# Layer 2 as 2x2-pixel blocks on even and odd column planes, with low halves made by accumulating transfers

## Chip, cores and metric

The kernel runs on one core of a Trainium2 chip. The metric is the device time of one execution in microseconds (us), lower is better. The kernel before took 244.48 us (median of three runs, 244.34 to 244.93).

## The reference

The input x is 16 images of 32 channels and 48 x 48 pixels. Each of two layers normalises x by group and adds a convolution to it:

```python
x = x + _L0_conv_ref(_gn(x), L0_conv_weight, L0_conv_bias)   # 9x9, weights made of Gaussians, zero padding, bias
x = x + _L1_conv_ref(_gn(x), L1_conv_weight)                 # 5x5, circular on a reflect-padded image
```

`_gn` subtracts the mean and divides by the standard deviation of each group of two channels of one image. Both convolutions go from 32 to 32 channels.

## The kernel before

x stays in SBUF as X. The 128 partitions are 4 neighbouring image rows times 32 channels, and the free axis runs over 8 pairs of images, 12 blocks of 4 rows, 2 images and 48 columns. A **pair** (two images) is the unit of layer 2, a **quad** (two pairs) that of layer 1; quads are counted 0 to 3, pairs 0 to 7.

Both layers use a fast convolution along the row blocks: sums of neighbouring blocks (**streams**) are convolved one by one, and sums of the products give the outputs. Layer 1 makes 8 streams of 384 columns for a quad; each needs 9 column taps. Layer 2 makes 4 streams of 416 columns (48 with padding to 52) for a pair; each needs 5 taps and gives 384 outputs. Streams are fp32 and are split into a high and a low fp16 half, and so are the weights; a product is the sum of three parts (high x high weights, low x high weights, high x low weights), so a layer-1 stream is 27 matmuls (L1425, `conv1`) and a layer-2 stream 15 (L1442, `conv2`).

What each engine does, in the order that is written out by hand for it:

- VectorE (DVE, `first_quad` to `last_steps`): streams (`streams1_near`, `streams1_ends`, `streams1_wide`, L660 to L726; `streams2`, L740 to L743), low halves as stream minus high half (`low_half`, L733), and outputs: `middle1`/`middle2` (L756, L757, L779, L780), `rows1`/`rows2` (L766, L785), `end1`/`end2` (L773, L791). `small_stats` (L625 to L644) is one block of nine small instructions that makes the scale of a normalisation; it waits in its middle for ScalarE's square root (`standard_deviation`, L1065).
- ScalarE (ACT): channel sums (`channel_sums`, L1059, two passes an image), normalisation (`normalise1`, L1092; `normalise2`, L1105), high halves (`high_half`, L1115), and the first product of each three (`read_m1`, L1126, `read_m2`, L1132).
- TensorE (PE): quad 0, quad 1, pairs 0 and 1, quad 2, pairs 2 and 3, quad 3, pairs 4 to 7. Small matmuls between streams reduce the channel sums (`stats`, L1375) and make the mean weight of layer 2 (`weight_mean`, L1397, after stream 3 of quad 1). They wait for the sums and hold up all matmuls behind them.
- SyncE (SP) issues loads and stores, and for each pair `shift` (L392 to L397): six transfers that write a copy of the pair moved by one row into Z, from which `normalise2` makes the padded P2. P2 and Z have two buffers each.
- POOL clears pads and normalises one image; it issues no transfer.

Engines meet through semaphores; an instruction that waits holds all behind it on its engine. The last pair is stored in parts, by SP and by ACT, as its outputs end.

Of the kernel before, what the change touches and what calls it, by code (L numbers as in the profile page):

```python
# [37 lines left out]
P = 128  # L38
# [7 lines left out]
ROW = IMG * W  # L46
PAIR = T * ROW
GROUPS = 16
N_GROUP = (C // GROUPS) * H * W
K1, K2 = 9, 5  # L50
PAD1 = 4

NT = PAD1 + 1
KB1, KB2 = 3, 2
NE = KB1 * RB
NW2 = KB2 * RB
OUTN = 384
M1, M2 = 6, 3
TILES1, TILES2 = T // M1, T // M2
W2 = W + 4  # L60
ROW2 = IMG * W2
S2N = TILES2 * ROW2

ROWS1 = M1 + 2
NT1 = 2 * TILES1
S1 = (1, 2, 7, 0, 5, 6, 3, 4)
S2 = (1, 2, 0, 3)
# [20 lines left out]
OUT_FACTORS = (1 / 2, -1 / 2, 1.0, -1.0)  # L88
# [8 lines left out]
JUNK = C * KB2 * RB * K2 // 2  # L97
# [11 lines left out]
ZDMA = 6  # L109
# [3 lines left out]
BANKS1 = ((0, 1, 2, 3, 4, 0, 6, 5), (1, 0, 2, 3, 4, 1, 0, 5), (1, 0, 2, 3, 4, 1, 0, 5), (0, 1, 2, 3, 4, 0, 1, 5))  # L113

LAST_BANK = 3
HALF2 = OUTN // 2
BANKS2 = ((6, 2, 3, 0), (1, 4, 5, 6)) * 3 + ((2, 3, 0, 1), (4, 5, 6, 2))
# [30 lines left out]
def build(nc, x, w0, bias, w1, tables, out):  # L148
    with ExitStack() as ctx:
# [10 lines left out]
        NZ, NPAD = (T + 1) * ROW, (T + 1) * ROW2  # L160
        work = sb("work", [P, 6 * K1 * P])
        Z = [work[:, b * NZ:(b + 1) * NZ] for b in range(2)]
        P2 = [work[:, 2 * NZ + b * NPAD:2 * NZ + (b + 1) * NPAD] for b in range(2)]
        S2AT = 2 * NZ + 2 * NPAD
        s32_2 = work[:, S2AT:S2AT + 4 * S2N].rearrange("p (i e) -> p i e", e=S2N)
# [6 lines left out]
        hi = {1: sb("hi1", [P, 8, OUTN], F16), 2: sb("hi2", [P, 4, S2N], F16)}  # L172
        lo = {1: sb("lo1", [P, 8, OUTN], F16), 2: sb("lo2", [P, 4, S2N], F16)}

        whl = sb("whl", [P, 2, 8, K1 * P], F16)
        wh = {1: whl[:, 0, :, :], 2: sb("wh2", [P, 4, K2 * P], F16)}
        wl = {1: whl[:, 1, :, :], 2: sb("wl2", [P, 4, K2 * P], F16)}
        mb = {c: sb(f"mb{c}", [P, OUTN]) for c in (1, 2)}
        ps = {c: sb(f"ps{c}", [P, OUTN]) for c in (1, 2)}
        pd = {c: sb(f"pd{c}", [P, OUTN]) for c in (1, 2)}  # L180
# [39 lines left out]
        stage = sb("stage", [P, C, NW2 * K2])  # L220
        g2t = sb("g2t", [P, 4, K2, P])
# [19 lines left out]
        stored = sem("stored")  # L241
# [18 lines left out]
        parts_done = sem("parts_done")  # L260
        s_done = {c: sem(f"s{c}_done") for c in (1, 2)}
# [3 lines left out]
        lo_done = {c: sem(f"lo{c}_done") for c in (1, 2)}  # L265
# [10 lines left out]
        ends2_ready = sem("ends2_ready")  # L276
# [6 lines left out]
        def image(n, i):  # L283
            return pair(n).rearrange("p (t m x) -> p t m x", t=T, m=IMG)[:, :, i, :]
# [45 lines left out]

# [30 lines left out]
        def block2(b):  # L361
            e0 = (KB2 - 1 - b) * RB
            return stage[:, :, :].rearrange("p o (e j) -> p j e o", j=K2)[:, :, e0:e0 + RB, :]

        def w2_at(i):
            return g2t[:, i, :, :].rearrange("p j (e o) -> p j e o", o=C)

        def flat2(v):
            return v.rearrange("p j e -> p (j e)")

        PADDED2 = ((1, 1 + W, 1, 0, W, 1), (0, W2, W2 - 1, 1, 3, 1), (W + 1, W + 3, 1, W - 2, W - 4, -1))

# [10 lines left out]
        def _(sp):  # L383
# [3 lines left out]
            def shift(n):  # L387
                zf, src = Z[n % 2], pair(n)
                sp.wait_ge(out_done[1], 20 * (n // 2 + 1))
                wait(sp, norm_done[2], IMG * (n - 1))  # L390
                done = z_loaded[n % 2]
                sp.dma_start(zf[C:P, 0:PAIR], src[0:P - C, :]).then_inc(done, 16)  # L392
                sp.dma_start(zf[0:C, ROW:ROW + PAIR], src[P - C:P, :]).then_inc(done, 16)
                ends = ((0, 0, 1), (1, T, H - 2), (2, T, H - 3), (3, T, 2))
                for k, t, r in ends:
                    kr, tr = r % RB, r // RB
                    sp.dma_start(zf[k * C:(k + 1) * C, t * ROW:(t + 1) * ROW],  # L397
                                 src[kr * C:(kr + 1) * C, tr * ROW:(tr + 1) * ROW]).then_inc(done, 16)
# [8 lines left out]
            def store(n):  # L407
                sp.wait_ge(out_done[2], 5 * (n + 1))
                sp.dma_start(dram_pair(out, n), pair(n)).then_inc(stored, 16)

# [3 lines left out]
            sp.dma_start(stage[:, :, :], w1).then_inc(stage_loaded, 16)  # L414
# [5 lines left out]
            for qd in range(NQ):  # L420
                shift(2 * qd)
                shift(2 * qd + 1)
                if qd > 0:
                    store(2 * qd - 2)
                    store(2 * qd - 1)
            store(NP - 2)

            sp.wait_ge(out_done[2], 5 * NP - 1)
            sp.dma_start(tile_rows(dram_pair(out, NP - 1))[:, :, 0:2 * ROW], tile_rows(pair(NP - 1))[:, :, 0:2 * ROW]).then_inc(stored, 16)
            sp.wait_ge(stored, 16 * (NP + 2))  # L430
# [3 lines left out]
        def _(dve):  # L434
# [148 lines left out]
            def low_layer2():  # L583
                dve.wait_ge(sums2_ready, 2)
                dve.wait_ge(ends2_ready, 2)
                for k, i in enumerate(S2):
                    dve.wait_ge(wh2_done, k + 1)
                    stt(wl[2][:, i, :], flat2(g2t[:, i, :, :]), wsc[:, 0:1], wh[2][:, i, :], ALU.mult,
                        ALU.subtract).then_inc(wl2_done, 1)
# [72 lines left out]
            def first_stream2():  # L662
# [3 lines left out]
                for h in range(2):  # L666
                    at = slice(h * TILES1, (h + 1) * TILES1)
                    by_image = gsc[1][:, h * IMG:(h + 1) * IMG].unsqueeze(1).unsqueeze(3).to_broadcast([P, TILES1, IMG, W])
                    ins = tt(by_image1(s32_1[:, 2, :])[:, at, :, :], by_image1(banks[:, NEAR_BANK[2], 0:OUTN])[:, at, :, :], by_image, ALU.mult)
# [16 lines left out]

            def stream1(qd, i):
                wait(dve, hi_done[1], 8 * qd)
                wait(dve, lo_done[1], 8 * qd)
# [19 lines left out]
            def end_part1(qd, i):  # L709
                wait(dve, hi_done[1], 8 * qd)  # L710
                wait(dve, lo_done[1], 8 * qd)
# [16 lines left out]
            def low_half(c, n, k):  # L728
                i = (order1(n) if c == 1 else S2)[k]
                per = 8 if c == 1 else 4  # L730
                dve.wait_ge(hi_done[c], per * n + k + 1)
                src = s32_1[:, i, :] if c == 1 else s32_2[:, i, :]
                tt(lo[c][:, i, :], src, hi[c][:, i, :], ALU.subtract).then_inc(lo_done[c], 1)  # L733

            def streams2(n):

                dve.wait_ge(norm_done[2], IMG * (n + 1))
                wait(dve, hi_done[2], 4 * n)
                wait(dve, lo_done[2], 4 * n)
# [8 lines left out]
            def product2(n, k):  # L748
                return banks[:, BANKS2[n][k], 0:OUTN]

            def middle1(qd, g):
# [4 lines left out]
                stt(ps[1][:, :], product1(qd, k), f, mb[1][:, :], ALU.mult, ALU.add).then_inc(mid_done[1], 1)  # L756
                stt(pd[1][:, :], product1(qd, k), -f, mb[1][:, :], ALU.mult, ALU.add).then_inc(mid_done[1], 1)  # L757

            def rows1(qd, g):
                for which, src, factors in ((0, ps, EVEN_ROWS), (1, pd, ODD_ROWS)):  # L760
                    dve.wait_ge(mid_done[1], 6 * qd + 2 * g + which + 1)
                    for i in range(3):
# [3 lines left out]
                        stt(out1(qd, k), tiled1(src[1][:, :]), factors[g][i], out1(qd, k), ALU.mult, ALU.add).then_inc(out_done[1], 1)  # L766
# [803 lines left out]
```

## Time and profile before

| | us |
|---|---|
| median of the runs | 244.48 |
| span of the profiled execution, first to last instruction | 242.7 |
| TensorE matmul busy | 232.7 (96%), 1447 matmuls |
| VectorE busy | 212.9 (88%) |
| ScalarE busy | 155.7 (64%) |
| POOL busy | 4.4 (2%) |

The page gives no time of the profiled execution other than its span; the 1.8 us between it and the median stand for what lies around the span. Busy is the time in which an engine has an instruction running. An engine may be full in one stage and wait in another, so the stages are read one by one.

### The profile page before, as it was taken

To read this page: it belongs to the slowest core of one execution; us is meant where nothing else is said; L and a number is where in the kernel's file an instruction comes from. 1 tells how busy PE (TensorE), PEld (TensorE's weight loads), DVE (VectorE), ACT (ScalarE), POOL (GpSimd) and SP (SyncE) were. 2 spreads that over 40 slices of the span, in tenths; PEclk is the share of its full clock that TensorE was granted. 3 is DMA by queue.
4 is the path that set the end of the run, shared out by engine and by line. 5 is a ranking of instruction groups with operands and counts; after the bars stand their busy time and mean duration, and the time that the engine had idled before them with its cause. 6 is when DMAs were issued, how large, how long until landed. Compare 5 with 4: busy or idle time off the path is not lost.

```text
span 242.7 us, 4170 instructions
## 1 busy us (share of the span) xinstructions
PE 232.7 (96%) x1447; PEld 144.7 (60%) x1447; DVE 212.9 (88%) x463; ACT 155.7 (64%) x333; POOL 4.4 (2%) x12
## 2 busy tenths in 40 slices
PE   5699999899999999999999999999999999999995
PEld 5467666555566665555666665556666665655554
DVE  4989999699999999999989998999997359978943
ACT  5888898999399567999537592537358003569210
POOL 1000000050000000000000000000000000000000
DMA  6980022220015000003412000063020001521123
GB/s 207 379 332 4 6 72 54 69 64 0 3 41 167 7 1 0 0 3 101 136 75 97 0 4 0 12 185 115 1 100 0 0 0 46 163 101 55 48 97 97
DMA packets 8709, 17.24 MB, mean 71 GB/s; under 512 B 3312, under 2 KB 5616, under 8 KB 8688
## 3 DMA queue, kind: packets, MB, share of 16 engines
q1 hardware_dynamic: 7712, 16.64, 20.9%
q10 hardware_dynamic: 976, 0.34, 0.5%
q8 instruction: 11, 0.18, 0.3%
q14 instruction: 10, 0.08, 0.1%
HBM read 5.57 MB, written 4.72 MB: 42 GB/s over the span
## 4 chain that ended last, share of the span: by engine, by line
PE 71%; DVE 16%; ACT 6%; issue 3%; DMA 2%; ACTq 0%; DVEq 0%
PE banks L1425 34%; PE banks L1442 33%; DVE X L766 4%; PE banks L1389 3%; ACT junk L1059 3%; DVE lo L733 2%; DMA tab<-in_tables 2%; DVE whl L563 2%; PE banks L1501 1%; DVE work L558 1%; DVE s L703 1%; DVE partU L719 1%; ACT hi L1115 1%; PE banks L1375 1%; DVE s L706 1%
## 5 line engine op out<-in xcount | busy, mean ns | idle before, releaser
L1425 PE MATMUL banks<-hi,whl 128*128 128x360 f16 (+4 forms) x576 | 99.1, 320 | 1.4 <-ACT hi L1115 1.2
L1425 PEld LDWEIGHTS banks<-hi,whl 128*128 128x128 f16 x576 | 56.0, 99 | 35.7 <-issue 1.7
L1425 PE MATMUL banks<-lo,whl 128*128 128x376 f16 (+4 forms) x288 | 51.6, 320 | 0.5 <-DVE lo L733 0.5
L1059 ACT ACTIVATE junk<-X 128x576 bf16<-128x576 f32 x58 | 39.5, 681 | 2.1 <-DVE X L766 0.5
L1425 PEld LDWEIGHTS banks<-lo,whl 128*128 128x128 f16 x288 | 28.0, 98 | 17.9 <-DVE lo L733 1.1
L1442 PE MATMUL banks<-lo,wh 128*128 128x384 f16 (+1 forms) x165 | 31.8, 323 | 0.0
L1442 PE MATMUL banks<-hi,wh 128*128 128x384 f16 (+1 forms) x165 | 31.8, 323 | 0.0
L1442 PE MATMUL banks<-hi,wl 128*128 128x384 f16 (+1 forms) x165 | 31.8, 323 | 0.0
L1115 ACT CAST hi<-work 128x416 f16<-128x416 f32 x32 | 16.6, 536 | 19.9 <-PE banks L1442 14.1
L1115 ACT CAST hi<-s 128x384 f16<-128x384 f32 x32 | 15.3, 508 | 17.9 <-DVE s L700 12.2
L1105 ACT ACTIVATE work<-work,gof,gsc 128x26 f32<-128x26 f32 (+1 forms) x48 | 23.3, 576 | 3.6 <-DVE gof L644 3.6
L1442 PEld LDWEIGHTS banks<-hi,wl 128*128 128x128 f16 x165 | 16.0, 97 | 10.5
L1442 PEld LDWEIGHTS banks<-lo,wh 128*128 128x128 f16 x165 | 16.0, 97 | 10.5
L1442 PEld LDWEIGHTS banks<-hi,wh 128*128 128x128 f16 x165 | 16.0, 98 | 10.4
L733 DVE TENSOR_TENSOR lo<-work,hi 128x416 f16<-128x416 f32 x32 | 17.4, 586 | 1.6 <-ACT hi L1115 1.5
L766 DVE SCALAR_TENSOR_TENSOR X<-pd,X 128x384 f32<-128x384 f32 x36 | 18.1, 560 | 0.0
L766 DVE SCALAR_TENSOR_TENSOR X<-ps,X 128x384 f32<-128x384 f32 x36 | 18.1, 560 | 0.0
L1092 ACT ACTIVATE P<-X,gof,gsc 128x336 f32<-128x336 f32 x30 | 17.7, 654 | 0.5 <-DVE gof L644 0.5
L733 DVE TENSOR_TENSOR lo<-s,hi 128x384 f16<-128x384 f32 x32 | 16.5, 553 | 0.4
L756 DVE SCALAR_TENSOR_TENSOR ps<-banks,mb 128x384 f32<-128x384 f32 x12 | 6.7, 556 | 8.2 <-PE banks L1425 7.6
L1126 ACT ACTIVATE mb<-banks,bias 128x384 f32<-128x384 f32 x12 | 6.9, 571 | 8.2 <-PE banks L1425 8.2
L1059 ACT ACTIVATION_READ_ACCUMULATOR junk<-X 128x1 f32 x58 | 10.8, 187 | 0.0
(138 smaller groups left out, 231.7 us busy)
## 6 DMA issues: line engine op xcount, KB each, us to landing
X<-in_x SPq DMA_DIRECT2D x8, 576.0 KB, 9.6
out<-X SPq DMA_DIRECT2D x7, 576.0 KB, 3.0
work<-X SPq DMA_DIRECT2D x8, 432.0 KB, 3.8
whl<-work SPq DMA_DIRECT2D x24, 64.0 KB, 2.0
work<-X SPq DMA_DIRECT2D x8, 144.0 KB, 3.6
stage<-in_w SPq DMA_DIRECT2D x1, 640.0 KB, 7.6
work<-X SPq DMA_DIRECT2D x32, 12.0 KB, 2.3
out<-X SPq DMA_DIRECT2D x1, 384.0 KB, 2.6
```

The source lines that it names most:

```text
L563: tt(made_taps(wl, i), weight1(i), made_taps(wh, i), ALU.subtract).then_inc(wl1_done, 1)
L733: tt(lo[c][:, i, :], src, hi[c][:, i, :], ALU.subtract).then_inc(lo_done[c], 1)
L756: stt(ps[1][:, :], product1(qd, k), f, mb[1][:, :], ALU.mult, ALU.add).then_inc(mid_done[1], 1)
L766: stt(out1(qd, k), tiled1(src[1][:, :]), factors[g][i], out1(qd, k), ALU.mult, ALU.add).then_inc(out_done[1], 1)
L1059: nc.scalar.activation(waste, image(n, m), function, accum_out=sums[c][:, col:col + 1]).then_inc(sums_done[c], 1)
L1092: ins = nc.scalar.activation(dst, src, ACT.Identity, bias=gof[1][:, i:i + 1], scale=gsc[1][:, i:i + 1])
L1105: ins = nc.scalar.activation(dst[:, :, d0:d1_:ds_], src[:, :, s0:s1:ss], ACT.Identity, bias=gof[2][:, i:i + 1], scale=gsc[2][:, i:i + 1])
L1115: nc.scalar.copy(hi[c][:, i, :], src).then_inc(hi_done[c], 1)
L1126: nc.scalar.activation(mb[1][:, :], src, ACT.Identity, bias=bias_c[1 if g == 0 else 2][:, 0:1], scale=FIRST1[g]).then_inc(m_read[1], 1)
L1389: ins = nc.tensor.matmul(dst, factor, out1(0, row), start=(step == 0), stop=(step == len(terms) - 1))
L1425: ins = nc.tensor.matmul(dst[:, :, o0:o1], w[1][:, i, t * P:(t + 1) * P], src[:, :, o0 + dx:o1 + dx], start=(first and part == 0 and t == ...
L1442: ins = nc.tensor.matmul(dst, wbuf[2][:, i, j * P:(j + 1) * P], src[:, rows, t:t + W], start=(part == 0 and t == 0), stop=(part == 2 and t ...
```

## The change

Layer 2 now takes blocks of 2 x 2 pixels: x is stored as an even and an odd column plane of 24 columns, a partition is 2 rows x 2 columns x 32 channels after `shift`, and a pair has 6 streams (of 312 columns, 288 outputs) with 3 column taps each, in 4 output rows of blocks instead of 3. Its weights are laid out by the host, and six combinations are made on VectorE. Layer 1 keeps its streams, but a tap that moves by an odd number of columns reads the other plane and becomes two matmuls of half the columns (13 matmuls in a part instead of 9).

Low halves, for layer 2 and for quads 1 to 3 of layer 1, leave VectorE: ScalarE writes the high half and then minus the stream in fp16 into the low buffer, and POOL issues a transfer that adds the fp32 stream to it. The part with the low half comes last among the three. Outputs of layer 2 no longer go into X: `prefill` stores layer 1's result to the output, and `store` on POOL's queue adds a pair's 576 KB to it.

`shift` issues 14 transfers a pair. P2 has one buffer. On TensorE the order is quad 0, quad 1, pairs 0 and 1, quad 2, pair 2, quad 3, pairs 3 to 7, and `share_banks` gives out the banks by age.

```diff
-M1, M2 = 6, 3
+M1, M2 = 6, 4
+PE_ORDER = (("quad", 0), ("quad", 1), ("pair", 0), ("pair", 1), ("quad", 2), ("pair", 2), ("quad", 3),
+            ("pair", 3), ("pair", 4), ("pair", 5), ("pair", 6), ("pair", 7))
+STATS_AFTER = {("quad", 1, 4): (2, 0), ("quad", 1, 6): (1, 2), ("quad", 2, 0): (1, 3), ("quad", 2, 2): (2, 1),
+               ("quad", 3, 0): (2, 2), ("pair", 4, 2): (2, 3)}
...
             for qd in range(NQ):
                 shift(2 * qd)
+                prefill(2 * qd)
+                prefill(2 * qd + 1)
                 shift(2 * qd + 1)
...
+                stt(alpha2.rearrange("p h (u y) -> p h u y", y=ROW2), rows_of_two(P2, 1), -4.0, rows_of_two(P2, 2),
+                    ALU.mult, ALU.add).then_inc(parts2_done, 1)
+                tt(delta2, halves[:, :, ROW2:U2 * ROW2], halves[:, :, 0:T * ROW2], ALU.subtract).then_inc(parts2_done, 1)
+                tt(s32_2[:, 0, :], alpha2[:, 0, :], alpha2[:, 1, :], ALU.add).then_inc(s_done[2], 1)
+                tt(s32_2[:, 1, :], alpha2[:, 0, :], alpha2[:, 1, :], ALU.subtract).then_inc(s_done[2], 1)
...
+            def high_two1(n, g):
+                at = two1(g)
+                act.wait_ge(s_done[1], 8 * n + 2 * g + 2)
+                act.wait_ge(conv_mm[1], 8 * (n - 1) + 2 * g + 2)
+                nc.scalar.copy(hi[1][:, at, :], s32_1[:, at, :]).then_inc(hi_done[1], 2)
+                nc.scalar.mul(lo[1][:, at, :], s32_1[:, at, :], -1.0).then_inc(negative1_done, 1)
...
+            def lows1(qd, gs):
+                for g in gs:
+                    at = two1(g)
+                    pool.wait_ge(negative1_done, 4 * (qd - 1) + g + 1)
+                    pool.dma_start(lo[1][:, at, :], s32_1[:, at, :], accum_op=ALU.add).then_inc(lo1_landed[g], 16)
...
+            def store(n):
+                pool.wait_ge(prefilled[n], 64)
+                pool.wait_ge(out_done[2], 6 * (n + 1))
+                pool.dma_start(dram_pair(out, n), u2[n % 2], accum_op=ALU.add).then_inc(stored[n % 2], 16)
```

`high_two` and `lows2` do the same for two streams of a pair at a time, `highs2` for all six. VectorE's order after the change, from quad 1 on, is: weights of layer 2, outputs of quad 1 and `streams2(0)`, `streams2(1)` between them, then `streams1_near(2)`, the rest of quad 2's streams with `out2(0)` (two `middle2`, `rows2`, two `end2`) between, `out2(1)`; then outputs of quad 2, `streams2(2)`, quad 3's streams with `out2(2)`; `streams2(3)`, outputs of quad 3 with `streams2(4)` between; at last four plain sums, `out2(3)`, `streams2(5)`, `small_stats`, `streams2(6)`, `out2(4)`, `streams2(7)`, `out2(5)`, `out2(6)`, `out2(7)`. ScalarE's order, where it is cut most:

```diff
             normalise2(0)
-            high_halves(2, 0, range(4))
+            highs2(0)
             read_m1(1, 1)
             standard_deviation(1, 2)
             normalise2(1)
             read_m1(1, 2)
-            read_m2(0)
-            normalise1(2, range(2))
-            high_halves(2, 1, range(2))
-            normalise1(2, range(2, 4))
...
+            highs2(1)
+            normalise1(2, range(4))
+            read_m2(0, 0)
+            high_two1(2, 0)
+            channel_sums(1, 3, range(1))
+            read_m2(0, 1)
+            channel_sums(1, 3, range(1, 2))
+            read_m2(1, 0)
+            high_two1(2, 1)
+            channel_sums(1, 3, range(2, 4))
```

## Rows read from the trace of the kernel before

**Rows 1.** Windows of core 0 by stage: bounds, length, busy (instructions) by engine, clock, DMA, GB/s.

```profile
58.50:92.44 33.94, 33.60 (x217) 20.86 (x215) 32.90 (x70) 23.88 (x51) 0.00 (x0) 1.00 0.14 39
...
112.27:146.40 34.13, 34.13 (x222) 21.41 (x220) 32.64 (x77) 23.17 (x53) 0.00 (x0) 1.00 0.23 73
...
220.04:240.07 20.03, 19.99 (x136) 12.63 (x134) 14.05 (x29) 6.73 (x13) 0.00 (x0) 1.00 0.20 77
```

**Rows 2.** The chain that ended last, in order of time: start us, us, what.

```profile
43.06 0.78 ACT junk L1059 x2
...
88.20 4.25 PE banks L1425 x27
...
92.44 19.82 PE banks L1442 x120
...
210.25 29.80 PE banks L1442 x195
```

**Rows 3.** Timeline of VectorE, 55 to 204 us: start us, us, instruction, count.

```profile
55.52 1.03 DVE L694 TENSOR_TENSOR s<-partU 128x384 f32<-128x384 f32 x2
...
59.27 0.95 DVE L678 TENSOR_TENSOR partA<-P 128x768 f32<-128x768 f32 x1
...
61.00 1.49 DVE L766 SCALAR_TENSOR_TENSOR X<-ps,X 128x384 f32<-128x384 f32 x3
...
76.26 0.15 DVE L572 TENSOR_SCALAR wclamp<-banks 128x1 f32<-128x1 f32 x1
...
84.63 0.16 DVE L625 COPY mom<-banks 128x8 f32<-128x8 f32 x1
...
86.65 3.27 DVE L588 SCALAR_TENSOR_TENSOR wl<-g2t,wsc,wh 128x640 f16<-128x640 f32 x4
...
89.84 0.58 DVE L740 TENSOR_TENSOR work<-work 128x416 f32<-128x416 f32 x1
...
103.57 0.61 DVE L779 SCALAR_TENSOR_TENSOR ps<-banks,osc,mb 128x384 f32<-128x384 f32 x1
...
107.70 1.03 DVE L694 TENSOR_TENSOR s<-partU 128x384 f32<-128x384 f32 x2
...
202.59 1.49 DVE L766 SCALAR_TENSOR_TENSOR X<-pd,X 128x384 f32<-128x384 f32 x3
```

**Rows 4.** ScalarE's instructions by form: busy us, mean ns of one, idle before.

```profile
L1115 ACT CAST hi<-s 128x384 f16<-128x384 f32 x32 | 15.3, 508 | 17.9 <-DVE s L700 12.2 <-DVE s L706 5.7
...
L1142 ACT CAST whl<-work 128x640 f16<-128x640 f32 x5 | 3.6, 721 | 0.2
...
L1105 ACT ACTIVATE work<-work,gof,gsc 128x624 f32<-128x624 f32 x16 | 14.6, 911 | 3.6 <-DVE gof L644 3.6
L1105 ACT ACTIVATE work<-work,gof,gsc 128x26 f32<-128x26 f32 x32 | 11.1, 408 | 0.0
```

**Rows 5.** Timeline of ScalarE around 102 us.

```profile
101.77 2.34 ACT L1092 ACTIVATE P<-X,gof,gsc 128x336 f32<-128x336 f32 x4
```

**Rows 6.** Timeline of SyncE's queue, 70 to 75 us.

```profile
70.68 0.59 SPq L392 DMA_DIRECT2D work<-X  x1
...
71.95 2.89 SPq L397 DMA_DIRECT2D work<-X  x4
```

**Rows 7.** Issues of transfers on the page: count, KB each, us from issue to landing.

```profile
X<-in_x SPq DMA_DIRECT2D x8, 576.0 KB, 9.6
...
out<-X SPq DMA_DIRECT2D x7, 576.0 KB, 3.0
...
work<-X SPq DMA_DIRECT2D x8, 432.0 KB, 3.8
...
whl<-work SPq DMA_DIRECT2D x24, 64.0 KB, 2.0
```

**Rows 8.** Timeline of TensorE around 74 us.

```profile
74.46 0.28 PE L1397 MATMUL banks<-wabs,ones 128*128 128x1 f32 x2
```

**Rows 9.** Longest waits of the span: us in total, times, longest us.

```profile
PE banks L1425 <- ACT hi L1115: 1.2, 2, 0.9
```

More of the change, by code:

```diff
@@ L260, in build @@
         parts_done = sem("parts_done")
+        parts2_done = sem("parts2_done")
+        negative_done = sem("negative_done")
+        lo2_landed = [sem(f"lo2_landed{g}") for g in range(3)]
         s_done = {c: sem(f"s{c}_done") for c in (1, 2)}
@@ L421, in _ @@
                 shift(2 * qd)
+                prefill(2 * qd)
+                prefill(2 * qd + 1)
                 shift(2 * qd + 1)
[L423 to L430, printed above, removed]
+            for b in range(2):
+                sp.wait_ge(stored[b], 16 * NQ)
         @block.vector
@@ new lines, in high_two, with highs2 @@
+            def high_two(n, g):
+                at, b = slice(2 * g, 2 * g + 2), n % 2
+                act.wait_ge(s_done[2], 5 * n + (2, 4, 5)[g])
+                wait(act, conv_mm[2], NS2 * (n - 2) + 2 * g + 2)
+                nc.scalar.copy(hi[2][:, b, at, :], s32_2[:, at, :]).then_inc(hi_done[2], 1)
+                nc.scalar.mul(lo[2][:, b, at, :], s32_2[:, at, :], -1.0).then_inc(negative_done, 1)
+            def highs2(n):
+                for g in range(3):
+                    high_two(n, g)
@@ L1422, in conv1 @@
                         dx = t - PAD1
-                        o0, o1 = max(0, -dx), W - max(0, dx)
-                        src = xbuf[1][:, i, :].rearrange("p (r x) -> p r x", x=W)
-                        ins = nc.tensor.matmul(dst[:, :, o0:o1], w[1][:, i, t * P:(t + 1) * P], src[:, :, o0 + dx:o1 + dx],
-                                               start=(first and part == 0 and t == taps[0]),
-                                               stop=(last and part == 2 and t == taps[-1]))
+                        weights = w[1][:, i, t * P:(t + 1) * P]
@@ new lines, in conv1 @@
+                        begins, ends = first and part == order[0] and t == taps[0], last and part == order[-1] and t == taps[-1]
+                        if dx % 2 == 0:
+                            o0, o1 = max(0, -dx // 2), HW - max(0, dx // 2)
+                            src = xbuf[1][:, i, :].rearrange("p (r x) -> p r x", x=HW)
+                            ins = nc.tensor.matmul(dst.rearrange("p h q r x -> p (h q r) x")[:, :, o0:o1], weights,
+                                                   src[:, :, o0 + dx // 2:o1 + dx // 2], start=begins, stop=ends)
+                        else:
+                            src = by_plane1(xbuf[1][:, i, :])
+                            for q in range(2):
+                                e = (dx + q - (1 - q)) // 2
+                                o0, o1 = max(0, -e), HW - max(0, e)
+                                ins = nc.tensor.matmul(dst[:, :, q, :, o0:o1], weights, src[:, :, 1 - q, :, o0 + e:o1 + e],
+                                                       start=False, stop=ends and q == 1)
@@ L1435, in conv2 @@
                     if part == 0:
-                        pe.wait_ge(hi_done[2], 4 * n + k + 1)
-                    if part == 1:
-                        pe.wait_ge(lo_done[2], 4 * n + k + 1)
-                    src = xbuf[2][:, i, :].rearrange("p (r x) -> p r x", x=W2)
-                    for t in range(K2):
-                        j = K2 - 1 - t
-                        ins = nc.tensor.matmul(dst, wbuf[2][:, i, j * P:(j + 1) * P], src[:, rows, t:t + W],
-                                               start=(part == 0 and t == 0), stop=(part == 2 and t == K2 - 1))
+                        pe.wait_ge(hi_done[2], 3 * n + g + 1)
@@ L1444, in conv2 @@
+                    if part == 2:
+                        pe.wait_ge(lo2_landed[g], 16 * (n + 1))
+                    src = xbuf[2][:, b, k, :].rearrange("p (r x) -> p r x", x=HW2)
+                    for a in range(B2):
+                        ins = nc.tensor.matmul(dst, wbuf[2][:, k, a * P:(a + 1) * P], src[:, :, a:a + HW],
+                                               start=(part == 0 and a == 0), stop=(part == 2 and a == B2 - 1))
                 ins.then_inc(conv_mm[2], 1)
```

675 lines of the change are left out of this document (346 added, 329 removed).

## The prediction

> **What bounds the kernel now.** First the windows by stage [rows 1]. From 92.44 us on TensorE is busy all the time (34.13 of 34.13, 19.99 of 20.03) at a granted clock of 1.00. VectorE is nearly as full up to the end of quad 2 (32.90 of 33.94, 32.64 of 34.13) and loose only at the end (14.05 of 20.03). Then the chain of waits [rows 2]: after quad 1 it is matmuls behind matmuls. So TensorE sets the time, VectorE stands right behind it, and time saved on TensorE counts only as far as the written orders of VectorE and ScalarE deliver streams earlier. The timelines [rows 3 to 5] tell at which time they deliver now.
>
> **TensorE's work.** 27 layer-1 matmuls take 4.25 us, 120 of 384 columns 19.82 us, so 0.165 each; in the last row of [rows 2] 165 of 384 and 30 of 192 columns take 29.80 us, which leaves 29.80 - 27.26 = 2.54 us for the 30, 0.085 each. So a column costs 0.080/192 us = 0.42 ns and a matmul 0.005 us beside it. Layer 2 goes from 465 x 0.165 + 30 x 0.085 = 79 us to 8 x 6 x 9 = 432 matmuls of 288 columns at 0.125 us = 54 us. Layer 1 keeps its columns and gains 4 matmuls in each of 96 parts: 384 x 0.005 = 1.8 us. Net: -23.6 us; a pair takes 6.75 us and a layer-1 stream 4.31.
>
> **VectorE's work** [rows 3]. One instruction of 384 elements lasts 0.56 us, of 768 0.95, so 1.02 ns an element; three in a row take 1.49, so 0.47 for each that follows. With a scale read from memory it is 0.06 more (0.61). A pair cost 4 streams and 4 low halves at 0.50, middles, rows and ends 2 x 0.53 + 3 x 0.47 + 2 x 0.53: 7.5 us. It will cost streams of 624, 1248, 4 x 312 and 624 elements (4.35), four middles (1.7), four rows (1.5) and two ends (0.85) of 288: 8.4 us. That is +7 us for eight pairs, against 24 low halves of layer 1 that go: -11.2. The weights (six sums of 384, lows of 1536 and 768) cost about what they did. So VectorE loses 4 of its 212.9 us: **TensorE is relieved, VectorE is not**.
>
> **ScalarE's work** [rows 4]: 0.51 us for a cast of 384 and 0.72 for 640, 0.83 ns an element, some 0.1 less in a row. Two layer-1 streams now take two casts of 768 (1.46 us), a pair six of 624 (3.65, four of 416 before). `normalise2` is two passes of 676 (0.86 in a row), two small ones (0.35) and a wait on itself, estimated at 0.2: 2.6 us. `normalise1` stays at 2 x 2.34 us [rows 5], a pass of `channel_sums` at 0.8 [rows 2].
>
> **SP's and POOL's queues.** SP takes 0.59 us for an issue and 0.72 for a small one [rows 6]. `shift` goes from 4.1 us to 6 x 0.6 + 8 x 0.72 = 9.4, and 8 prefills (4.8) stand between two shifts. In the middle this is covered by VectorE and ScalarE; in the tail it comes in below. POOL was idle. A store on it stands ahead of later low halves, but each `out2` ends before those are made (quad 2: `out2(0)` 126.5, low halves behind it 134), so it holds none up. P2's single buffer costs nothing either: `normalise2(n+1)` starts after `streams2(n)` has read it in the order of ScalarE anyway. An accumulating transfer is shown nowhere before. Its bounds are the 64 KB copy (2.0 us) and the loads under full traffic (9.6); I take 3.8, the row of 432 KB inside SBUF, nearest to its 312 to 384 KB, and for the last store 4.0, a little over the plain 3.0 as it reads the output too [rows 7]. The Trainium skill (DMA: Bandwidth & Descriptors, Anatomy of one DMA) gives 2.0 us plus bytes over 436 GB/s for transfers issued by GpSimd, an estimate of 2.9 us; by it the sum would be about 1.5 us lower. The 3.8 us of the row stand against it here.
>
> **The sum, as times on the trace's clock.** (1) Quad 1. Its first two streams stand at 56.55 as before [rows 3]; high halves by 57.3, minus halves by 58.05, landed at 61.9. The matmuls with high halves last until 60.2, then TensorE waits 1.7. It ends stream 3 at 76.2, so the weight mean comes at 76.3 instead of 74.46 [rows 8]. VectorE, without 8 low halves, is there at 72.5 and waits: it goes on at 76.3, where it was before (76.26). The 3.8 us saved there are lost.
>
> (2) `streams2(0)` then starts at 89.6 (89.84 before) and is whole at 94.0. `highs2(0)` (3.65) keeps ScalarE until 96.7 with a read; only then comes the square root that `small_stats(1,2)` waits for on VectorE: 2.1 us of wait. The block otherwise takes 2.0 (84.63 to 86.65). `streams2(1)` starts at 101.6 and ends at 106.0, `highs2(1)` at 108.2. Only behind it stands `normalise1` of quad 2 (4.7): 112.9. VectorE waits 5.9 us for it in `streams1_near(2)`, whose streams are there at 115.9 instead of 108.7 [rows 3]. Queued behind that wait are the outputs of quad 1 and of pair 0. Quad 2 starts at 116.7; it started at 112.27.
>
> (3) After quad 2's first stream (122.6, with 1.6 of wait for its low half) stands `stats(1,3)`. Two of the four `channel_sums(1,3)` are behind `high_two1(2,1)`, which needs end streams (123.3): they end at 128.0. TensorE waits 5.5 us, and all matmuls with it. `stats(2,1)` costs another 1.2. Quad 2 ends at 138.15 + 5 x 4.31 = 159.7, against 146.4: **13.3 us late**.
>
> (4) From there only one pair instead of two stands before quad 3: 166.4. A wait of 4.3 on VectorE (a `read_m2` behind `channel_sums`) uses up most of the slack; quad 3 ends at 201.7. VectorE's chain over `streams2(3)`, square root, outputs and `streams2(4)` gives the last output of quad 3 at 209.5, against 204.08 [rows 3]: 49.8 us after quad 2 instead of 57.7, **7.9 won back**.
>
> (5) The tail is a chain on VectorE: sums 2.7, `out2(3)` 4.1, `streams2(5)` 4.4, statistics behind `highs2(5)` 3.4, `normalise2(6)` 2.6, `streams2(6)` 4.4, `out2(4)` 4.1: 235.3. SP is as late: 9.4 + 4.8 + 9.4 + 2.3 for landing after 209.5 is 235.4. `normalise2(7)` 238.2, `streams2(7)` 242.6, three `out2` 254.9, store 258.9. Pair 7's last low half lands at 248.6, its matmuls end at 249.6, covered by `out2`. The tail takes 49.4 instead of 38.6 us: **10.8 lost**.
>
> Together 13.3 - 7.9 + 10.8 = +16.2: a span of 258.9 and, with the 1.8 us around it, **260.7 us**. With transfers at 2.0 us it is 257, at 9.6 about 276 (5.8 each at the head and the store, some 4 in between). Waits that I count in series and that overlap in part may take up to 8 off, so this case alone reaches from 252 to 276.
>
> **Rivals.** (a) The orders fit better than I lay them: VectorE never waits for ScalarE. Then its work bounds: 76.3 + 144 (busy from there to the end, layer 2's +7 and 16 low halves less) + store 4 + 1.8 = 226 us, over the 223 that TensorE would need (242.7 - 23.6 + 1.8 for the later store + 1.8). For it speaks that VectorE hardly waits now; against it that three waits of (2) and (3) follow from the order on ScalarE. It decides if quad 2 is normalised by 107 us; 18% for any gain, between 226 and 243.
>
> (b) TensorE's clock falls. In every window it is granted 1.00, and no wait of TensorE after 20 us exceeds 0.9 us [rows 9], so no row shows it after 5.5. If the streams after (3) ran at half speed for two streams, they would cost 8.6 more: 269 us, 10%. The Trainium skill (TensorE: Matmul & The Clock Gate, What's actually happening) has the clock go from 2.4 to 1.2 GHz in idle stretches; it speaks against this change, and the trace cannot say whether these suffice.
>
> (c) Transfers on POOL's queue take 9.6 us: 276, 7%. (d) The change doesn't do what it says, as halves of matmuls cost as much as whole ones: 3 quads x 96 x 0.08 = +23, 284 us; the 192-column matmuls at 0.085 speak against it: 2%. (e) Gain and loss cancel: 3%.
>
> **Chances.** Forecast 60%, (a) 18%, (b) 10%, (c) 7%, (d) 2%, (e) 3%. Within 0.3% of 244.48 counts as no change, about what a measurement of this kernel can tell: slower 0.79, same 0.03, faster 0.18. The range of 8 in 10 is 240 to 276: it leaves out most of (a) and all beyond (c).
>
> **What would show it.** Right: TensorE's rows have gaps, one of about 5 us before `stats(1,3)` with ScalarE's sums as releaser; VectorE waits for `normalise1` near 107 us; busy 209 us on VectorE and 209 on TensorE; a last stretch with VectorE full and TensorE waiting. Wrong: TensorE full beyond 115 us as now, low halves that land in 2 us or less, or quad 2 starting at or before 112 us.

## Result and profile after

The changed kernel takes **284.63 us** (median of four runs, 282.84 to 285.42) against 244.50 us for the kernel before in the same session: ratio **1.163**, 95% interval 1.159 to 1.167. The forecast of a loss holds; the size, 260.7 us in a range of 240 to 276, does not. The profiled execution took 282.84 us and has a span of 281.0, so 1.8 us lie around it, as before. It is the fastest of its kernel's four (that of e1 below is the slowest of its four, 277.54 us against 273.31 to 274.03), so spans and medians do not differ by quite the same amounts.

First the windows by stage of the kernel after, with the columns of [rows 1]: the end of quad 1, pairs 0 and 1, quad 2, quad 3, and the tail in two pieces.

```profile
58.00:94.40 36.40, 35.27 (x321) 27.75 (x319) 30.72 (x66) 22.00 (x44) 3.98 (x4) 1.00 0.47 90
94.40:128.10 33.70, 20.04 (x109) 12.29 (x109) 25.18 (x54) 24.34 (x47) 7.28 (x9) 0.75 0.38 54
128.10:162.40 34.30, 34.30 (x315) 27.36 (x314) 25.55 (x63) 22.54 (x46) 5.96 (x7) 1.00 0.68 120
...
169.70:212.50 42.80, 36.31 (x316) 28.44 (x315) 29.07 (x62) 25.31 (x47) 8.96 (x10) 0.92 0.64 109
212.50:252.90 40.40, 26.51 (x174) 18.09 (x172) 24.96 (x55) 18.02 (x33) 6.86 (x8) 0.82 0.62 114
252.90:272.70 19.80, 15.68 (x99) 10.66 (x99) 16.92 (x37) 7.11 (x12) 4.30 (x5) 0.77 0.59 85
```

TensorE, hardly idle before, now works 20.04 of 33.70 us in pairs 0 and 1 and 26.51 of 40.40 in the first piece of the tail. VectorE is not full there either (25.18, 24.96). The granted clock, 1.00 in every window before, is 0.75 to 0.92 in the four windows in which TensorE waits most. It is made of stretches at 1.00 and at 0.50 (2.4 and 1.2 GHz), of which these are two:

```profile
99.00:101.00 2.00, 2.00 (x10) 1.26 (x9) 2.00 (x5) 1.87 (x4) 0.00 (x0) 0.50 0.86 93
...
181.20:183.20 2.00, 2.00 (x11) 1.34 (x9) 1.89 (x4) 0.00 (x0) 0.91 (x1) 0.50 1.21 225
```

Who waits for whom stands in the waits of the kernel after: total us, times, longest us. They answer to [rows 9], where TensorE's longest wait behind a high half was 0.9.

```profile
DVE arg L811 <- ACT work L1156: 13.1, 2, 10.5
...
PE banks L1545 <- DVE pd L868: 10.0, 3, 5.0
PE banks L1545 <- DMA lo<-w2f: 8.6, 2, 5.6
PE banks L1545 <- ACT mb L1195: 8.0, 2, 5.6
PE banks L1465 <- ACT junk L1103: 6.5, 1, 6.5
DVE partU L724 <- ACT P L1136: 5.9, 1, 5.9
DVE wclamp L638 <- PE banks L1487: 4.6, 1, 4.6
PE banks L1545 <- DVE pd L843: 3.0, 1, 3.0
```

"PE banks <- DVE pd" and "<- ACT mb" are products that wait until VectorE's `middle1`/`middle2` (L843, L868) or ScalarE's `read_m2` (L1195) have read an older product out of the same bank. "PE banks L1465 <- ACT junk" is `stats(2,2)` behind `channel_sums(2,2)`. The 10.5 us of VectorE are `streams2(7)` waiting for `normalise2(7)`, and 5.9 is the wait for `normalise1(2)`. TensorE's timeline has the waits of pairs 0 and 1 and the one for `stats(2,2)`, each in brackets with its releaser:

```profile
98.27 0.86 PE L1545 MATMUL banks<-lo,wh 128*128 128x288 f16 x3 [2.99 <-DMA lo<-w2f]
...
107.98 0.55 PE L1545 MATMUL banks<-hi,wh 128*128 128x288 f16 x3 [3.00 <-DVE pd L843]
...
114.30 0.55 PE L1545 MATMUL banks<-hi,wh 128*128 128x288 f16 x3 [2.35 <-ACT mb L1195]
...
120.64 0.90 PE L1545 MATMUL banks<-hi,wh 128*128 128x288 f16 x3 [4.97 <-DVE pd L868]
...
180.61 0.60 PE L1465 MATMUL banks<-sums,tab 128*128 128x8 f32 x2 [6.49 <-ACT junk L1103]
```

The chain that ended last was matmuls behind matmuls in [rows 2]. In the tail after, it runs through SyncE's queue (start us, us, what; L449 to L456 are `shift`, L463 `prefill`, L1150 `normalise2`).

```profile
214.06 2.44 DVE X L852 x5
216.51 0.50 SPq L449
217.06 0.59 SPq L450
...
225.32 0.61 SPq L463
...
230.12 1.57 SPq L463
231.74 1.64 SPq L463
233.48 1.81 SPq L449
235.33 1.62 SPq L450
...
240.53 9.75 issue
250.28 1.81 ACT work L1150 x2
...
258.30 11.08 PE banks L1545 x72
```

An issue of `shift(6)` takes 0.59 us, as in [rows 6]. The prefills take 8.06 us for eight, and those of `shift(7)` behind them up to 1.81 each, 13.5 us for fourteen, the last at 245.8. ScalarE stands idle for 9.75 us ahead of `normalise2(7)`. The profile names no releaser there ("issue"); by the program it is the landing of `shift(7)`, and e1 tests that.

The transfers on the page, to be held against [rows 7]: count, KB each, us from issue to landing.

```profile
out<-X SPq DMA_DIRECT2D x32, 144.0 KB, 3.7
out<-work POOLq DMA_DIRECT2D x8, 576.0 KB, 6.3
lo<-w2f POOLq DMA_DIRECT2D x24, 156.0 KB, 3.7
lo<-s POOLq DMA_DIRECT2D x12, 192.0 KB, 4.4
```

### The profile page after: what moved, and what is told of

Read it like the earlier page. It is cut to its first block and busy times, and to the rows that moved or that the text cites. A ratio compares the mean times of both kernels' runs of the same rounds, so it can differ in the third digit from the quotient of the medians.

```text
span 281.0 us, 4982 instructions
## 1 busy us (share of the span) xinstructions
PE 226.0 (80%) x1768; PEld 169.0 (60%) x1768; DVE 208.3 (74%) x456; ACT 174.5 (62%) x337; POOL 43.4 (15%) x54
## 5 line engine op out<-in xcount | busy, mean ns | idle before, releaser
L1522 PE MATMUL banks<-hi,whl 128*128 128x368 f16 (+2 forms) x320 | 90.1, 323 | 0.5 <-ACT hi L1162 0.5
L1529 PE MATMUL banks<-hi,whl 128*128 128x184 f16 (+2 forms) x512 | 76.1, 247 | 1.0 <-DMA whl<-work 1.0
L1529 PEld LDWEIGHTS banks<-hi,whl 128*128 128x128 f16 x512 | 49.0, 99 | 18.3 <-DMA whl<-work 1.3
L1522 PE MATMUL banks<-lo,whl 128*128 128x368 f16 (+2 forms) x160 | 47.2, 321 | 1.7 <-DMA lo<-s 1.1
L1545 PE MATMUL banks<-hi,wh 128*128 128x288 f16 x144 | 30.7, 329 | 22.0 <-DVE pd L868 10.0
L1529 PE MATMUL banks<-lo,whl 128*128 128x184 f16 (+2 forms) x256 | 37.7, 245 | 0.0
L1545 PE MATMUL banks<-lo,wh 128*128 128x288 f16 x144 | 30.8, 330 | 8.6 <-DMA lo<-w2f 8.6
L1545 PEld LDWEIGHTS banks<-hi,wh 128*128 128x128 f16 x144 | 14.7, 109 | 31.3 <-DVE pd L868 11.4
L1417 POOL DMA_DIRECT2D lo<-w2f x24 | 20.5, 854 | 83.3 <-ACT lo L1178 83.3
L1522 PEld LDWEIGHTS banks<-hi,whl 128*128 128x128 f16 x320 | 31.1, 100 | 3.2 <-issue 0.8
L1177 ACT CAST hi<-w2f 128x624 f16<-128x624 f32 x24 | 16.8, 701 | 25.6 <-DVE w2f L823 25.6
L1545 PE MATMUL banks<-hi,wl 128*128 128x288 f16 x144 | 30.4, 326 | 0.0
L1150 ACT ACTIVATE work<-work,gof,gsc 128x676 f32<-128x676 f32 x16 | 14.4, 948 | 13.9 <-issue 9.8
```

Of the source, the lines that this page charges most:

```text
L1150: nc.scalar.activation(dst[:, :, m, :], src, ACT.Identity, bias=gof[2][:, i:i + 1], scale=gsc[2][:, i:i + 1]).then_inc(norm_done[2], 1)
L1177: nc.scalar.copy(hi[2][:, b, at, :], s32_2[:, at, :]).then_inc(hi_done[2], 1)
L1417: pool.dma_start(lo[2][:, b, at, :], s32_2[:, at, :], accum_op=ALU.add).then_inc(lo2_landed[g], 16)
L1522: ins = nc.tensor.matmul(dst.rearrange("p h q r x -> p (h q r) x")[:, :, o0:o1], weights, src[:, :, o0 + dx // 2:o1 + dx // 2], start=begi ...
L1529: ins = nc.tensor.matmul(dst[:, :, q, :, o0:o1], weights, src[:, :, 1 - q, :, o0 + e:o1 + e], start=False, stop=ends and q == 1)
L1545: ins = nc.tensor.matmul(dst, wbuf[2][:, k, a * P:(a + 1) * P], src[:, :, a:a + HW], start=(part == 0 and a == 0), stop=(part == 2 and a = ...
```

## Experiments

Each kernel was timed beside the kernel before; ratios are to that one, differences in us to the changed kernel's 284.63 unless another is named.

**e1: prefills behind both shifts.**

```diff
                 shift(2 * qd)
+                shift(2 * qd + 1)
                 prefill(2 * qd)
                 prefill(2 * qd + 1)
-                shift(2 * qd + 1)
```

> Edit: on SyncE's queue the eight prefills of a quad stand behind both of its shifts instead of between them; nothing else changes. Theory A (SyncE's queue sets the tail: shift(7) is issued behind eight prefills that take 8.1 us, and its own issues stretch to 13.5 us beside their bytes): shift(7) is issued from 225.3 to about 234, normalise2(7) starts at about 240.5 instead of 250.3, VectorE's wait of 10.5 us ahead of streams2(7) shrinks below 1, TensorE's wait of 5.6 us in pair 6 goes with it, and the time falls by 9 to 10 us, to about 275. Rival (the tail is set by VectorE's outputs and TensorE's banks anyhow): the wait moves and the time falls by less than 3 us. Rival (the stores then wait for the prefills): no change, with POOL's stores released by transfers into out.

274.02 us, ratio 1.120 (1.118 to 1.122): 10.6 us less. ScalarE's timeline of this run has `normalise2(7)` at

```profile
241.78 1.79 ACT L1150 ACTIVATE work<-work,gof,gsc 128x676 f32<-128x676 f32 x2
```

which is 23.9 us after the last output of quad 3 (217.85) instead of 33.8 (216.51 to 250.28). VectorE waits 0.8 us there instead of 10.5. Theory A holds: the order on SyncE's queue alone cost 10 us. One part was off: TensorE's long wait in pair 6 went from 5.6 to 4.0 us and now ends with a `middle2`, instead of going altogether. VectorE also waits 2.98 us in this trace, inside `streams2(7)`, for low halves to land.

**e2: stats(2,2) later.**

```diff
-               ("quad", 3, 0): (2, 2), ("pair", 4, 2): (2, 3)}
+               ("quad", 3, 2): (2, 2), ("pair", 4, 2): (2, 3)}
```

> Edit: TensorE takes stats(2,2) behind the third product of quad 3 instead of behind the first. Theory B (the forgotten wait: TensorE stands 6.49 us for channel_sums(2,2) with seven products of quad 3 queued behind it): that wait goes, quad 3 ends 6.5 to 8 us earlier on TensorE, VectorE's waits of 2.06 and 4.78 us ahead of middle1(3,1) and middle1(3,2) go, VectorE's own order then sets the outputs of quad 3 at about 210 instead of 216.5, and the time falls by about 6 us, to 278. Rival (small_stats(2,2) comes later and everything on VectorE behind it too): the time stays within 2 us.

278.69 us, ratio 1.139 (1.136 to 1.141): 5.9 us less. On TensorE's timeline the matmul of the statistics follows its stream with no wait, and the outputs of quad 3 end at 212.0.

```profile
182.78 0.28 PE L1465 MATMUL banks<-sums,tab 128*128 128x8 f32 x2
```

Theory B holds. Of the 6.2 us by which TensorE ends quad 3 earlier (206.3 instead of 212.5) the outputs keep 4.5: VectorE's order is next in line.

**e3: normalise1(2) ahead of highs2(1).**

```diff
             read_m1(1, 2)
+            normalise1(2, range(4))
             highs2(1)
-            normalise1(2, range(4))
```

> Edit: on ScalarE normalise1(2) goes ahead of highs2(1). Theory C (order on ScalarE holds VectorE 5.88 us, and through middle2(0,0) and the banks it holds TensorE in pair 1): ScalarE is idle from 101 to 105.5 waiting for streams2(1), and normalise1(2) takes 4.6 us, so it fits there; VectorE's wait of 5.88 goes, TensorE's waits of 2.35 and 4.97 us in pair 1 shrink, quad 2 starts at about 122 instead of 128.1, and the time falls by about 5 us, to 279. Rival (pair 1 waits for the high halves of its own streams instead, or the later statistics absorb the gain): less than 2 us.

279.64 us, ratio 1.143 (1.138 to 1.147): 5.0 us less. Its timeline on ScalarE (first two lines) and on VectorE:

```profile
100.93 4.58 ACT L1136 ACTIVATE P<-X,gof,gsc 128x336 f32<-128x336 f32 x8
105.59 0.71 ACT L1177 CAST hi<-w2f 128x624 f16<-128x624 f32 x1
```

```profile
107.91 0.95 DVE L724 TENSOR_TENSOR partU<-P 128x768 f32<-128x768 f32 x1
```

`normalise1(2)` fits into ScalarE's gap and `highs2(1)` starts where it did before (105.5). VectorE begins quad 2's streams at 107.91 instead of 113.80, TensorE's waits of 2.35 and 4.97 us in pair 1 become 1.50 and 2.02, and quad 2 starts at 123.1 instead of 128.1. Theory C holds.

**e4: layer 1's low halves back on VectorE.** For layer 1 this undoes the second half of the change's title. Layer 2's low halves stay with the transfers; no run takes those back.

```diff
-                nc.scalar.mul(lo[1][:, at, :], s32_1[:, at, :], -1.0).then_inc(negative1_done, 1)
...
+                low_halves(1, range(2))
...
-            lows1(1, range(4))
```

> Edit: the low halves of layer 1's streams in quads 1 to 3 are made on VectorE again, 24 subtractions at the places where the kernel before has them, and ScalarE's twelve negations and the twelve accumulating transfers go. Theory D (the transfers are hidden but for 1.1 us in quad 1, and the subtractions cost VectorE 24 x 0.54 = 13 us, of which its waits before the weight mean, normalise1(2) and middle1(3,2) cover more than half): slower by about 4 us, to 288 (0 to +8). Rival (the transfers' landing times of about 4 us and the negations on ScalarE are what makes the changed kernel slow): faster by 4 us or more.

287.85 us, ratio 1.178 (1.175 to 1.181): 3.2 us more. The source view has the subtractions (32 with those of quad 0):

```profile
L800 DVE TENSOR_TENSOR lo<-s,hi x32: 550/552/559, 18.9 to 191.1; 128x384 f16<-128x384 f32 x32
```

24 of them make 13.2 us of VectorE work, of which 3.2 reach the end, net of what ScalarE and POOL are spared. Theory D holds: the transfers for layer 1 are worth having, and the loss comes from elsewhere. Whether those of layer 2 are, behind which TensorE waits 8.6 us in two waits, is not shown.

**e6 and e8: does the granted clock cost anything?** Both put small fp32 matmuls into TensorE's waits, results unused.

```diff
+            def filling(n):
+                if n > 0:
+                    pe.wait_ge(stat_read, newest[0])
+                for _ in range(n):
+                    nc.tensor.matmul(banks[:, 7, P:2 * P], group_t, group_t, start=True, stop=True)
...
             def layer2(n, k):
                 bank = BANKS2[n][k]
+                filling(FILL.get((n, k), 0))
```

> Edit: the changed kernel, with small matmuls (128 columns, 0.11 us each at full clock, results unused, in a corner of the statistics bank) ahead of nine of TensorE's long waits: 20 in pair 0 before the low halves, 20 before its last product, 14 and 36 in pair 1, 48 before stats(2,2), 40 and 16 in pair 5, 40 and 14 in pair 6; each batch is shorter than the wait that it stands in. Nothing else changes. Theory E (TensorE's granted clock falls to one half after it has stood idle, and the half-clock matmuls behind the waits of pair 1, of stats(2,2) and of pair 6 are on the path): the granted clock stays at 1.00 in most of the stretches that now show 0.5, and the time falls by 3 to 6 us, to about 280. Rival (half-clock matmuls run where TensorE would wait anyhow): the clock rises and the time stays within 1 us. Rival (the small matmuls do not hold the clock): neither changes.

286.11 us, ratio 1.170 (1.168 to 1.172), at a mean clock of 0.992: 1.5 us more. The test is spoilt by its dose, as TensorE's timeline shows: 20 small matmuls stand as 40 entries of 0.12 us, longer together than the wait of 3.0 that they stand in, and 40 as 80.

```profile
95.20 4.71 PE L1599 MATMUL banks<-tab 128*128 128x128 f32 x40
...
230.41 9.19 PE L1599 MATMUL banks<-tab 128*128 128x128 f32 x80
```

> Edit: as e6_clock_fill, with about half as many small matmuls in each wait. In e6 the trace has two passes of 0.11 us for each of them, so that its batches (4.7 us ahead of pair 0's low halves, 9.2 us in pair 5) were longer than the waits of 3.0 and 5.6 us and held up the products behind them; here the batches are 11 and 11 in pair 0, 8 and 17 in pair 1, 25 before stats(2,2), 21 and 8 in pair 5, 21 and 8 in pair 6 (0.22 us each, so 2.4 us in a wait of 3.0 and 4.6 in one of 5.6). Theory E (the half clock is on the path): granted clock above 0.97 and 3 to 6 us faster than the changed kernel, about 280. Rival (the half-clock matmuls run where TensorE would soon wait again for VectorE, ScalarE or a landing): the clock rises as much and the time stays within 1.5 us of 284.6.

280.19 us, ratio 1.145 (1.138 to 1.153): 4.4 us less, by the intervals known to about 2 us (3.5 between the spans), at a mean clock of 0.983. Its windows, for the bounds of pairs 0 and 1, quad 3 and the tail's first piece:

```profile
94.40:128.10 33.70, 25.29 (x204) 20.73 (x203) 25.17 (x55) 24.34 (x46) 7.15 (x8) 1.00 0.37 54
...
169.70:212.50 42.80, 41.89 (x378) 34.30 (x376) 30.38 (x65) 25.33 (x47) 8.96 (x10) 1.00 0.63 109
212.50:252.90 40.40, 33.58 (x269) 27.57 (x268) 25.62 (x55) 19.10 (x35) 6.87 (x8) 0.98 0.62 115
```

Theory E holds in size and not everywhere in place. Pairs 0 and 1 now run at 1.00 instead of 0.75, and quad 2 still starts at 128.3: there the half-clock matmuls only ran into the next bank's wait. The gain comes behind `stats(2,2)` (outputs of quad 3 at 215.2, 1.3 us earlier) and in the tail (last output at 269.0 instead of 272.7, so another 2.4).

**e7: e1, e2 and e3 together.**

> Edit: the three changes of order together (prefills behind both shifts; stats(2,2) behind the third product of quad 3; normalise1(2) ahead of highs2(1)). If the three waits stand one behind the other on the path, their gains add: 284.6 - 10.2 - 6.1 - 5.0 = 263, and what is left over the kernel before, about 18 us, belongs to the change itself and not to its order. Rival (one hides the other): 268 or more. Rival (each was holding back something that the others would have let go): below 260.

262.95 us, ratio 1.080 (1.073 to 1.087). The three gains of 10.6, 5.9 and 5.0 leave 263.1 when added: within the interval of about 2 us, three waits one behind the other, none hidden by another. The tail that remains, first of e7 and then of the kernel before, each from the last output of quad 3 to the end of layer 2's matmuls or outputs (251.1, 240.1) and from there to the end:

```profile
206.10:251.10 45.00, 31.10 (x218) 21.61 (x216) 38.05 (x84) 23.90 (x43) 11.17 (x13) 0.85 0.82 139
251.10:259.60 8.50, 0.00 (x0) 0.00 (x0) 0.00 (x0) 0.00 (x0) 0.86 (x1) 0.56 0.49 75
```

```profile
204.10:240.10 36.00, 35.93 (x234) 22.12 (x232) 28.50 (x62) 16.48 (x35) 0.00 (x0) 1.00 0.28 95
240.10:242.70 2.60, 0.00 (x0) 0.00 (x0) 0.39 (x1) 0.00 (x0) 0.00 (x0) 1.00 0.34 95
```

Up to quad 3's outputs only 2 us are left of the loss. The tail was TensorE's (35.93 of 36.00); it is now VectorE's, with 38.05 us of work, 7 of waits and 8.5 behind the last output, where 2.6 us followed the last matmul before. That the 17 us left between the spans belong to the change, and that no order of its steps would win them back, is not shown; e9 to e12 try parts of it.

**e9: the last store by planes.** On top of e7.

```diff
+                for a in range(2):
+                    pool.wait_ge(out_done[2], 6 * n + 3 * (a + 1))
+                    pool.dma_start(dram_pair(out, n)[:, a * PLANE:(a + 1) * PLANE], u2[n % 2][:, a * PLANE:(a + 1) * PLANE],
+                                   accum_op=ALU.add).then_inc(stored[n % 2], 16)
```

> Edit: e7_three_orders, and the last pair's store goes out as two accumulating transfers of 288 KB, one for each column plane; VectorE finishes the even rows and the first end product first, so that the first plane can leave 1.4 us before the second. Theory F (the last store, 8.0 us from its issue to the end in e7, is a term of the end of its own that grows with its bytes): the part behind the last output shrinks to about 5.5 us and the time falls by 2 to 3 us, to 260.5. Rival (the landing is a fixed latency, or the second transfer queues behind the first): within 1 us of 263.

262.89 us, ratio 1.075 (1.068 to 1.081): no difference from e7. Transfers from 225 us on:

```profile
out<-work POOLq DMA_DIRECT2D x3, 576.0 KB, 6.3
...
out<-work POOLq DMA_DIRECT2D x2, 288.0 KB, 4.3
```

Theory F holds for the transfer and not for the time. Half the bytes land 2.0 us sooner, and the part behind the last output shrinks from 8.5 to 6.7 us. But the second half is issued at 252.3 where the whole was issued at 251.6, since in the new order VectorE waits 1.3 us for a product and ends 0.9 later. The span falls by 0.9 (258.7 from 259.6), which the times cannot tell from nothing.

**e10: the tail's order.** On top of e7.

```diff
-                out2(3)
-                streams2(5)
                 small_stats(2, NQ - 1)
+                streams2(5)
+                out2(3)
                 streams2(6)
...
+            standard_deviation(2, NQ - 1)
+            half_shift(act, 7, 0)
             highs2(5)
-            standard_deviation(2, NQ - 1)
```

> Edit: e7_three_orders, and in the tail stats(2,3) is taken behind pair 3, small_stats(2,3) stands ahead of streams2(5) and out2(3) on VectorE, the square root ahead of highs2(5) on ScalarE, and half of shift(7)'s fourteen transfers is issued from ScalarE's queue. Theory G (from quad 3's outputs on VectorE has 38 us of work and 7.2 us of waits, of which 2.7 stand before streams2(6), 1.7 before the reciprocal, 0.8 before streams2(7), 0.8 before the last outputs): those waits go for the greater part and the time falls by 4 us, to 259. Rival (TensorE's banks, now released later by out2(3), or the transfers' landing take over): within 1.5 us of 263.

267.27 us, ratio 1.090 (1.084 to 1.097): 4.3 us more than e7, a miss. The timelines of POOL (first two lines) and VectorE say why:

```profile
222.14 0.86 POOL L1427 DMA_DIRECT2D out<-work  x1 [22.22 <-DVE work L884]
222.69 2.97 POOL L1422 DMA_DIRECT2D lo<-w2f  x3
```

```profile
230.76 0.48 DVE L824 TENSOR_TENSOR w2f<-arg 128x312 f32<-128x312 f32 x1 [5.80 <-DMA lo<-w2f]
```

On POOL's queue `store(3)` stands ahead of `lows2(5)` and waits for `out2(3)`, which e10 had moved back. All three groups of low halves leave at 222.7 or later, though the first was ready at 217.8, and `streams2(6)` may not overwrite the streams before those transfers have read them.

**e11: e9 and e10 together.**

> Edit: e9 and e10 together. If VectorE's order and the store stand one behind the other, both gains add: about 256, still above the kernel before by some 12 us, which is then what the change itself costs. Rival (the store's gain comes only when TensorE is ahead of VectorE): 259.

266.79 us, ratio 1.090 (1.083 to 1.097): as e10, for e10's reason (`store(3)` at 220.5 ahead of `lows2(5)` at 221.0, and 5.6 us of wait in `streams2(6)`).

**e12: e10 with lows2(5) ahead of store(3) on POOL.**

```diff
-            store(3)
             lows2(5)
+            store(3)
             lows2(6)
```

> Edit: e10_tail_order, and on POOL's queue lows2(5) goes ahead of store(3). In e10 the trace has lows2(5) issued at 222.7 instead of 217.4, since store(3) in front of it waited for out2(3), which e10 moves behind streams2(5); VectorE then stood 5.8 us in streams2(6) for the landing of those low halves, and TensorE 4.7 us. Theory H (that one queue order turned e10's gain into a loss): POOL issues lows2(5) at about 218, the wait of 5.8 us goes, and the time is 267.3 - 6 to - 8 = 260, a little under e7's 263. Rival (the prefills' bytes beside these transfers hold the landing): 264 or more.

261.75 us, ratio 1.071 (1.068 to 1.074): 5.5 us less than e10, and VectorE's wait of 5.8 us is gone. Theory H holds. POOL issues `lows2(5)` from 216.6 on:

```profile
216.62 0.86 POOL L1422 DMA_DIRECT2D lo<-w2f  x1 [18.04 <-ACT lo L1181]
```

Against e7's 262.95 the intervals overlap; of the 4 us that e10 was to bring about 1 is left at best.

**e13: small matmuls on top of e12.**

> Edit: e12_pool_order, and small matmuls in TensorE's waits as in e8_clock_fill_short: 11 and 11 in pair 0, 5 in pair 1, 10 ahead of pair 5's low halves. In e7's trace the granted clock is below 1.00 in the stretch of pairs 0 and 1 and in pairs 5 and 6; VectorE's order is the tail's bound, so only the clock before quad 2 should still pay: 1 to 2 us under e12. Rival (VectorE bounds the stretch before quad 2 as well by now): within 1 us of e12.

262.50 us, ratio 1.076 (1.071 to 1.081): no gain. In pairs 0 and 1 the clock rises from 0.88 to 0.94 and quad 2 starts at 122.1 as in e12 (122.2): the clock before quad 2 has no price here either. No version came under the kernel before.

## Why the prediction was right in sign and wrong in size

The span was to be 258.9 and is 281.0. The 22.1 us between them are 3.1 up to the end of quad 2, 3.9 from there to the last output of quad 3, and 15.1 in the tail.

**Step (1) holds.** The weight mean came at 76.73 (76.3 forecast, 74.46 before [rows 8]) and VectorE waited 4.6 for it. The low halves of quad 1 held TensorE 1.1 us, not 1.7.

**Step (2) holds on VectorE and fails on TensorE.** `streams2(0)` ran from 90.5 to 95.0 (89.6 to 94.0), the square root cost 2.16 us (2.1) and `normalise1(2)` 5.88 (5.9). But "quad 2 starts at 116.7" left out TensorE's own buffers. With six products a pair in seven banks, pair 0's last product and three of pair 1 wait for an older product to be read, 3.0 + 2.35 + 4.97 + 0.35 us, besides 3.0 for pair 0's low halves. Quad 2 started at 128.1, 11.4 late. The sum had put these waits at nothing. e3 shows how far they hang on VectorE's wait: without it quad 2 starts 5.0 us earlier.

**Step (3) is wrong twice, and the errors nearly cancel.** The waits of 5.5 and 1.2 us for `stats(1,3)` and `stats(2,1)` did not come, nor the 1.6 for a low half. The sums of `stats(1,3)` ended at 129.0 (128.0), but TensorE, late from step (2), only got there at 132.4. Quad 2 ended at 162.8 (159.7). That this is only 3.1 off, with 11.4 too little and 8.3 too much in it, is luck.

**Step (4) forgot a wait of its own kind.** I placed a wait of 4.3 on VectorE behind `channel_sums(2,2)` (it was 4.45) and did not ask what those sums do to `stats(2,2)`, which stands after quad 3's first stream: 6.49 us of TensorE, seven streams behind it. From quad 2's end to the last output of quad 3 it took 53.7 us instead of 49.8; e2 gives back 5.9 in all.

**Step (5) is the largest error, of size and not of kind.** The tail was a chain over SyncE and VectorE, as written. The prefills went into the sum at 0.6 us each and took 1.0; `shift(7)` went in at 9.4 us and took 13.5, and 3.3 instead of 2.3 passed from its last issue to `normalise2(7)`. From quad 3's outputs to `normalise2(7)` it is 33.8 us instead of 25.9. I had written SyncE "is as late" as VectorE, at 235.4 and 235.3. VectorE's own chain took what was forecast (26.0 us for 25.8); it then waited 10.5 us for SyncE's. From there to the last output it is 22.4 instead of 19.5, as pair 6 waited for banks behind `normalise2(7)` and ran at half clock. The end behind the last output cost 8.3 us, not 4.0: the store, issued at 273.23, lands after 5.7, and the 2.1 us from there to the end of the span stand in no row. These are 7.9 + 2.9 + 4.3 = 15.1.

**The terms that held.** A layer-2 product of nine matmuls takes 1.13 us (1.125), a layer-1 stream 4.31; VectorE's busy time is 208.3 (209 forecast). TensorE's is 226.0 and not 209: the stretches at 0.50 hold some 29 us of it, and half of that, 15 us by estimate, is the price of the half clock. Small accumulating transfers land in 3.7 and 4.4 us, so the row of 432 KB (3.8) was the right neighbour. (The page counts their fp16 destination, 156 and 192 KB; the prediction's 312 to 384 KB are the fp32 source.) The Trainium skill (DMA: Bandwidth & Descriptors, Anatomy of one DMA) was quoted with 2.9; the trace is above it, and for the store of 576 KB, where the same fit would make 3.4 by estimate, it shows 6.3.

**The rivals.** (a) fell: VectorE is idle for 73 us of the span. (b) came true beside the main case, in other places than the one I gave and at 4.4 us instead of 8.6. After the wait of 2.99 us that ends at 98.27, matmuls ran at 0.50, and again after 4.97 us in pair 1 and 6.49 us at `stats(2,2)`. The Trainium skill (TensorE: Matmul & The Clock Gate, What's actually happening) has the clock at half rate after idle stretches, and the trace agrees; what it could not tell is that the stretches ahead of quad 2 would cost nothing. (c) fell except beside the prefills (5.7 to 7.3 us for the three low halves issued from 227.81 on). (d) fell with the stream times above, and that its price of 284 us is the measured time is chance. (e) fell.

The range failed because its upper end was built from one unknown, the transfers, at 9.6 us. Waits in a queue, in the banks and behind a sum had no bounds of their own, and each of them came.

## What to carry to other kernels

When a change takes work off the bounding engine but makes more and smaller pieces of it, walk through every shared buffer (here seven PSUM banks) and ask which engine's order frees each one: the wait sits on TensorE, its cause on VectorE or ScalarE. An issue on a DMA queue is a step like any other: count all that a queue holds ahead of the one transfer that something waits for, at the price that it has beside large transfers (here 1.0 to 1.8 us, against 0.59 alone). And after moving one engine's step, go through the queues that were ordered for its old place: e10 became 4.3 us slower by one line on POOL's queue that had stood right before, and moving that line brought 5.5 us back.

## What the runs showed of the hardware

- Issues on SyncE's queue are not of one price: 0.59 us each for `shift(6)`, 8.06 us for eight prefills of 144 KB, up to 1.81 for a `shift` transfer behind them in the tail.
- The granted clock stood at 0.50 for whole stretches behind waits of 2.99, 4.97 and 6.49 us. Small fp32 matmuls put into the waits raised it to 1.00 (from 0.75 in pairs 0 and 1). Over the whole kernel that is worth 4.4 us, and nothing in pairs 0 and 1, where TensorE only reaches its next wait sooner.
- An fp32 matmul of 128 columns stands in the trace as two entries (40 for 20, 4.71 us), so it costs 0.24 us at a granted clock of 1.00.
- An accumulating store of 288 KB lands in 4.3 us and one of 576 KB in 6.3 (medians), both well above the plain 3.0 us of [rows 7] for 576 KB.
